# A gated recurrence: VectorE takes the x products out of PSUM, update gates run ahead of tanh, and the first half's scan of h ahead of the second half's sum of r

**Profile.** How to read it: one execution, slowest core, us unless ns; L and a number is a source line. 1 busy time by engine, 2 the same in 40 slices (tenths; PEclk the granted TensorE clock), 3 DMA queues, 4 the chain that set the end, 5 groups by cost and what they waited for, 6 DMA issues and landing times.

```text
span 1772.1 us, 211898 instructions
## 1 busy us (share of the span) xinstructions
PE 1697.1 (96%) x94336; PEld 1359.4 (77%) x94336; DVE 1174.3 (66%) x5144; ACT 910.5 (51%) x4749; POOL 694.7 (39%) x2699
## 2 busy tenths in 40 slices
PE   4999999999999999999999999999999999999997
PEld 2777777777777777777777777777777777777775
DVE  3666666666666666666666666666666666666665
ACT  2455555555555555555555555555555555555554
POOL 1334344333443433443343443334434434434433
PEclk8999999999999999999999999999999999999999
DMA  6111111111111111111111111111111111111111
GB/s 188 31 44 48 46 39 38 48 47 44 48 35 45 43 49 46 44 36 47 44 48 46 39 38 48 47 44 48 35 44 43 50 46 44 36 47 44 48 46 38
DMA packets 195513, 83.66 MB, mean 47 GB/s; under 512 B 123568, under 2 KB 194992, under 8 KB 195504
## 3 DMA queue, kind: packets, MB, share of 16 engines
q1 hardware_dynamic: 194448, 82.87, 17.3%
q10 hardware_dynamic: 1056, 0.67, 0.1%
HBM read 49.50 MB, written 33.95 MB: 47 GB/s over the span
## 4 chain that ended last, share of the span: by engine, by line
PE 59%; DVE 25%; issue 5%; POOL 4%; ACT 4%; DMA 1%; POOLq 1%; ACTq 0%; SPq 0%; DVEq 0%
PE ps L265 37%; PE ps L274 12%; PE ps L256 9%; DVE h L464 6%; DVE m_pre L450 5%; DVE turned_rm L439 5%; DVE turned_r L432 4%; DVE m_pre_parts L456 2%; DVE turned_m L435 2%; POOL y L552 2%; ACT m_by L362 2%; ACT h_by L369 2%; POOL h L542 2%; DVE turned_z L443 1%; POOL h L544 1%
## 5 line engine op out<-in xcount | busy, mean ns | idle before, releaser
L265 PE MATMUL ps<-wh,h 128*8 128x64 f32 x65536 | 1209.5, 220 | 56.9 <-DVE h L464 37.1
L265 PEld LDWEIGHTS ps<-wh,h 128*8 128x8 f32 x65536 | 960.3, 93 | 387.6 <-DVE h L464 327.0
L542 POOL TENSOR_TENSOR h<-h 128x16 f32<-128x16 f32 x1026 | 224.9, 219 | 985.1 <-DVE h L464 980.4
L274 PE MATMUL ps<-w_parts,h 128*24 128x128 bf16 x24576 | 531.8, 219 | 0.0
L274 PEld LDWEIGHTS ps<-w_parts,h 128*24 128x24 bf16 x24576 | 431.0, 121 | 0.0
L256 PE MATMUL ps<-wx,x_grp 128*32 128x384 f32 x4096 | 424.4, 486 | 0.0
L464 DVE TENSOR_TENSOR_SCAN h<-h_by,h 128x48 f32<-128x48 f32 x1024 | 258.8, 253 | 216.8 <-ACT h_by L369 216.8
L362 ACT ACTIVATE m_by<-turned_r 128x16 f32<-128x16 f32 x512 | 120.6, 236 | 504.7 <-DVE turned_r L432 504.7
L432 DVE STREAM_TRANSPOSE turned_r<-ps 128x64 f32<-128x64 f32 x512 | 127.9, 250 | 320.4 <-PE ps L265 212.6
L544 POOL TENSOR_TENSOR h<-h 128x16 f32<-128x16 f32 x1026 | 225.1, 219 | 80.4
L443 DVE STREAM_TRANSPOSE turned_z<-ps 128x64 f32<-128x64 f32 x1024 | 237.2, 232 | 2.6 <-PE ps L265 2.5
(11 more groups left out here) (32 smaller groups left out, 531.8 us busy)
## 6 DMA issues: line engine op xcount, KB each, us to landing
x_rows<-xs_biased SPq DMA_DIRECT2D x129, 192.0 KB, 1.9
ahead<-x_rows SPq DMA_DIRECT2D x516, 32.0 KB
ahead<-x_rows SPq DMA_DIRECT2D x1032, 8.0 KB
x_sb<-in_x SPq DMA_DIRECT2D x34, 256.0 KB, 3.1
x_grp<-in_x SPq DMA_DIRECT2D x516, 16.0 KB, 1.7
out_h<-y SPq DMA_DIRECT2D x32, 256.0 KB, 2.7
wx<-in_w_x SPq DMA_DIRECT2D x4, 768.0 KB, 9.7
wh<-in_w_h SPq DMA_DIRECT2D x4, 512.0 KB, 7.3
```

What stands on the lines that cost most here:

```text
L265: mm = pe.matmul(ps[Q * j:Q * j + B, bank, 0:W], h_of(s - 1, k), wh[:, k, j, at:at + W], start=False, stop=(k == KC - 1), skip_group_check ...
L274: mm = pe.matmul(ps[Q * j:Q * j + PARTS * B, RM_BANK, 0:2 * W], parts_of(s - 1, k), w_parts[:, k, part, j], start=False, stop=(k == KC - 1 ...
L542: pool.tensor_tensor(mid(1, s, o), mid(0, s, o), mid_top(0, s, o), ALU.subtract).then_inc(left_once[o], 1)
```

**Old kernel.**

| what | value |
|---|---|
| time, median of 3 runs | 1776.34 us (1775.48 to 1777.22) |
| the profiled execution: time, span | 1774.11 us, 1772.1 us |
| granted TensorE clock, mean | 0.993 |
| PE busy | 1697.1 us (96%) |
| DVE, ACT, POOL busy | 1174.3 us (66%), 910.5 us (51%), 694.7 us (39%) |
| chain of waits by engine | PE 59%, DVE 25%, issue 5%, POOL 4%, ACT 4% |
| DVE waiting for `y` of GpSimd ahead of the transpose of r | 107.8 us, 127 times |
| ScalarE's copy of the x products, 384 columns, x128 | 467 to 475 ns each |

**Computes.**

```python
def step(h, x_t):                       # 512 steps, batch 8, width 512, float32
    fused = sigmoid(concatenate([x_t, h], -1) @ w_W + w_b)
    r, z = split(fused, 2, axis=-1)
    m = x_t @ wx_W + wx_b + r * (h @ wh_W + wh_b)
    h_new = z * h + (1.0 - z) * tanh(m)
    return h_new, h_new
_, hs = scan(step, h0, swapaxes(x, 0, 1))
return x + swapaxes(hs, 0, 1)
```

**Change tried.** VectorE adds the bias to the x products right from PSUM after the last scan of each fourth step; ScalarE's copy and GpSimd's addition of 384 columns go, and so do the tile `xs` and the semaphore `x_taken`. VectorE's wait for `y_added` comes at each even step, for a sum that lies two steps further back. On ScalarE, `update(o)` is issued ahead of `new(o, s)` (tanh) in both halves. On VectorE, `mix_h(0)` is issued ahead of `sum_r`. The transposed m and r are laid out with the chunk outside and the batch inside (`(c b)` where it was `(b c)`), and tanh reads in that order. SyncE's first relay of `ahead` moves into the loop.

```diff
-                act.activation(m_by[:, :, 1].rearrange("p (b c) -> p c b", c=HC), turned_r[:, :, 0:B], ACT.Sigmoid)\
+                act.activation(m_by[:, :, 1].rearrange("p (c b) -> p c b", b=B), turned_r[:, :, 0:B], ACT.Sigmoid)\
...
-                n_twice = h[:, (s - 1) % RING, o, 1:1 + REGION].rearrange("p (i w) -> p i w", w=TRI)[:, :, 0::2]
-                pre = (m_pre[:, :, 1], m_pre_parts[:, :, PARTS])[o]
-                act.activation(n_twice, pre.unsqueeze(2).to_broadcast([P, HB, 2]), ACT.Tanh)\
+                n_twice = h[:, (s - 1) % RING, o, 1:1 + REGION].rearrange("p (b c w) -> p c b w", c=HC, w=TRI)[:, :, :, 0::2]
+                pre = (m_pre[:, :, 1], m_pre_parts[:, :, PARTS])[o].rearrange("p (c b) -> p c b", b=B)
+                act.activation(n_twice, pre.unsqueeze(3).to_broadcast([P, HC, B, 2]), ACT.Tanh)\
...
                 reset_first()
+                act.wait_ge(z_turned[0], nxt)
+                update(0)
                 act.wait_ge(m_pre_ready[0], nxt)
                 new(0, s)
-                act.wait_ge(z_turned[0], nxt)
-                update(0)
...
                 put_rm(slot, t)
+                act.wait_ge(z_turned[1], nxt)
+                update(1)
                 act.wait_ge(m_pre_ready[1], nxt)
                 new(1, s)
-                act.wait_ge(z_turned[1], nxt)
-                update(1)
                 put_z(slot, t)
-                if s % RING == RING - 1:
-                    act.wait_ge(x_product, held(act, i * PER_BLOCK + (s // RING + 3)))
-                    act.wait_ge(x_biased, held(act, i * PER_BLOCK + (s // RING + 2)))
-                    take_x()
...
-                return dve.transpose(turned_m.rearrange("p g (b c) w -> p c g w b", c=HC),
+                return dve.transpose(turned_m.rearrange("p g (c b) w -> p c g w b", b=B),
...
-                return dve.transpose(turned_rm.rearrange("p g (b c) w -> p g c w b", c=HC),
-                                     ps[:, RM_BANK, 0:2 * W].rearrange("p (g c q) -> p g c q", g=2, q=Q))
+                return dve.transpose(turned_rm.rearrange("p g (c b) w -> p (g c) w b", b=B),
+                                     ps[:, RM_BANK, 0:2 * W].rearrange("p (c q) -> p c q", q=Q))
...
-                if s % RING == 0:
-                    dve.wait_ge(y_added, held(dve, t0 + (s + STEPS)))
+                if s % 2 == 0:
+                    dve.wait_ge(y_added, held(dve, t0 + (s + STEPS - RING + 2)))
                 turn_r().then_inc(r_turned, 1)
...
                 turn_rm().then_inc(rm_turned, 1)
+                mix_h(0, s, nxt)
                 dve.wait_ge(rm_turned, nxt)
                 sum_r().then_inc(r_summed, 1)
-                mix_h(0, s, nxt)
...
                 mix_h(1, s, nxt)
+                if s % RING == RING - 1:
+                    g = s // RING
+                    dve.wait_ge(x_product, held(dve, i * PER_BLOCK + (g + 3)))
+                    dve.wait_ge(ahead_loaded[(g + 1) % SLOTS],
+                                held(dve, (i * (PER_BLOCK // SLOTS) + ((g + 1) // SLOTS + 1)) * LANDED))
+                    add_bias(X_BANK)
...
-                    if s % RING == RING - 1:
-                        g = s // RING
-                        pool.wait_ge(x_taken, held(pool, i * PER_BLOCK + (g + 3)))
-                        pool.wait_ge(ahead_loaded[(g + 1) % SLOTS],
-                                     held(pool, (i * (PER_BLOCK // SLOTS) + ((g + 1) // SLOTS + 1)) * LANDED))
-                        add_bias()
```

More of the change, by code:

```diff
@@ L81, in build @@
         bias_x = sb("bias_x", [P, COLS])
-        xs = sb("xs", [P, COLS])
         xs_biased = sb("xs_biased", [P, COLS])
@@ L164, in build @@
         x_used = [sem(f"x_used{k}") for k in range(KC - 1)]
-        x_taken = sem("x_taken")
         x_biased = sem("x_biased")
@@ L218, in _ @@
             sp.dma_start(x_sb[:, :, TOK:2 * TOK], x_flat[:, :, TOK:2 * TOK]).then_inc(x_loaded, 16)
-            sp.wait_ge(x_biased, 2)
-            sp.wait_ge(ahead_loaded[0], LANDED)
-            put_ahead(sp, 1, 2 * 16)
             with sp.Fori(0, BLOCKS) as i:
@@ L226, in _ @@
                 sp.dma_start(x_sb[:, :, cols], x_flat[:, :, cols]).then_inc(x_loaded, 16)
+                sp.wait_ge(x_biased, sp.snap(i * PER_BLOCK + 2))
+                put_ahead(sp, 1, sp.snap((i * PER_BLOCK + 2) * 16))
                 for g in range(PER_BLOCK):
@@ L236, in _ @@
                         load_x_grp(k, grp_cols)
-                    sp.wait_ge(x_biased, sp.snap(i * PER_BLOCK + (g + 3)))
-                    put_ahead(sp, g % SLOTS, sp.snap((i * PER_BLOCK + (g + 3)) * 16))
+                    if g < PER_BLOCK - 1:
+                        sp.wait_ge(x_biased, sp.snap(i * PER_BLOCK + (g + 3)))
+                        put_ahead(sp, g % SLOTS, sp.snap((i * PER_BLOCK + (g + 3)) * 16))
                 sp.wait_ge(y_added, sp.snap(i * STEPS + 2 * STEPS))
@@ L247, in _ @@
             for slot in range(SLOTS):
-                sp.wait_ge(ahead_loaded[slot], (GROUPS // SLOTS + 1) * LANDED)
+                sp.wait_ge(ahead_loaded[slot], (GROUPS // SLOTS + 1 - slot) * LANDED)
             sp.wait_ge(y_stored, 16 * (BLOCKS + 2))
@@ L340, in _ @@
                     if s == 0:
-                        pe.wait_ge(x_taken, taken)
+                        pe.wait_ge(x_biased, taken)
                     last = x_products(s, x_grp[:, s, :])
@@ L356, in put_z @@
                 act.activation(ps[:, Z_BANK[1], 0:W], ahead[:, slot, t, at:at + W], ACT.Copy).then_inc(z_ahead, 1)
-            def take_x():
-                return act.activation(xs[:, :], ps[:, X_BANK, 0:COLS], ACT.Copy).then_inc(x_taken, 1)
             def reset_first():
-                act.activation(m_by[:, :, 1].rearrange("p (b c) -> p c b", c=HC), turned_r[:, :, 0:B], ACT.Sigmoid)\
+                act.activation(m_by[:, :, 1].rearrange("p (c b) -> p c b", b=B), turned_r[:, :, 0:B], ACT.Sigmoid)\
                     .then_inc(r_ready[0], 1)
@@ L460, in mix_h @@
             def mix_h(o, s, nxt):
+                dve.wait_ge(tanh_ready[o], nxt)
                 dve.wait_ge(z_ready[o], nxt)
-                dve.wait_ge(tanh_ready[o], nxt)
                 dve.tensor_tensor_scan(h[:, s % RING, o, 0:REGION], h_by[:, o].rearrange("p i w -> p (i w)"),
@@ L466, in mix_h, with add_bias, step @@
                     .then_inc(h_ready[o], 1)
-            def step(t0, s):
+            def add_bias(bank):
+                dve.tensor_tensor(xs_biased[:, :], ps[:, bank, 0:COLS], bias_x[:, :], ALU.add).then_inc(x_biased, 1)
+            def step(i, t0, s):
                 nxt = held(dve, t0 + (s + 1))
                 dve.wait_ge(r_done, nxt)
-                if s % RING == 0:
-                    dve.wait_ge(y_added, held(dve, t0 + (s + STEPS)))
+                if s % 2 == 0:
+                    dve.wait_ge(y_added, held(dve, t0 + (s + STEPS - RING + 2)))
                 turn_r().then_inc(r_turned, 1)
@@ L515, in _ @@
             dve.wait_ge(bias_x_loaded, 16)
-            add_bias(0)
+            dve.wait_ge(x_product, 1)
+            add_bias(X_BANK)
             for k in range(KC):
@@ L526, in _ @@
                 dve.tensor_tensor(w_rest[:, k], w_rest[:, k], w_parts[:, k, 1], ALU.subtract).then_inc(rest_twice, 1)
-            dve.wait_ge(x_left, 16)
-            add_bias(1)
+            dve.wait_ge(x_product, 2)
+            dve.wait_ge(ahead_loaded[0], LANDED)
+            add_bias(X_BANK + 1)
             with nc.Fori(0, BLOCKS, engines=(mybir.EngineType.DVE,), hint_back_edge=True) as i:
@@ L531, in _ @@
                 for s in range(STEPS):
-                    step(t0, s)
+                    step(i, t0, s)
         @block.gpsimd
         def _(pool):
-            def add_bias():
-                pool.tensor_tensor(xs_biased[:, :], xs[:, :], bias_x[:, :], ALU.add).then_inc(x_biased, 1)
             def part(o, s, after):
```

**Effect.** The edit saved 3.2% of the run time.

The changed kernel takes 1718.64 us, median of 4 runs (1717.43 to 1718.91), where the kernel before took 1776.03 us beside it. The ratio is 0.9675, with a 95% interval of 0.9658 to 0.9691: 57.4 us less. The span of its profiled execution is 1715.7 us (before 1772.1), at a granted clock of 0.995.

What follows compares the result with a forecast made beforehand. It took the loop through the second half of h to set the pace, though PE is busy nearly throughout; 127 x (0.47 + 0.08) = 70 us off 1776 gives 1706 us, range 1682 to 1732.

Steps and rivals of the forecast that it cites:

- The late step: One step per group of four: 0.31 us for VectorE's y wait plus 0.16 for GpSimd's addition, 0.47 us, all regained.
- VectorE's own addition of the bias fits in the idle time: On VectorE: the addition should cost about ScalarE's copy, 0.47 us, and fit into 0.54 us of idle time.
- the way to a slower kernel: VectorE's addition collides with GpSimd's two subtractions, sum-of-r delay exceeds gate saving; about 1783 us; slower by over 0.2%: chance 0.03.
- The two new orders cancel: In every step: gate order saves about 0.13 us, the delayed sum of r costs 0.12 or so; net about 0.02.
- The gates ahead of tanh: On ScalarE: second half's scan of h can start some 0.03 us behind tanh, saving about 0.13 us a step.
- the sum delayed by 0.12 us: On VectorE: the first scan of h, now ahead of the sum of r, delays it by 0.12 us or so.
- 0.08 us a group: Net gain of the two new orders over a group of four steps, at about 0.02 us a step.
- The new wait for y should never bind: VectorE's moved wait asks for a sum two steps older, so it should never bind.

**Why the prediction was near, and where its steps missed.**

The prediction was 1706 us, in a range of 1682 to 1732, for the measured 1718.6. The kernel before took 1776.0.

**The main cause.** The gain of 57 us comes from GpSimd no longer adding the bias. With ScalarE's copy and GpSimd's addition put back alone, the kernel took 1775.3 us, as long as before. Of the 57 us, 20 also need VectorE's wait for y to be moved: with the addition gone but the old wait put back, the kernel took 1739.0 us. The addition of 128 x 384 values occupies GpSimd for 1.01 us at the head of each group of four steps; VectorE's scan of m, with two inputs in SBUF, starts meanwhile and ends only 0.08 us behind it, after 0.70 us for 0.23. tanh and VectorE's own next instructions come later with it, and the step takes 3.75 us for 3.27; in step 4 of each block of 16, which a transfer makes late in the changed kernel (below), it is 3.75 for 3.47. 96 x 0.48 + 32 x 0.28 = 55 us. VectorE's own addition reads the products from PSUM, takes 0.56 us in a gap where it had nothing to do, and leaves the next transpose on time.

**The late step was sized right and split wrongly.** The first step of each group of four was late in the kernel before. The prediction gave 0.47 us to it and said that all of it comes back; it went from 3.70 to 3.27 us, 0.43. But it put 0.31 of that down to VectorE's wait for GpSimd's y and 0.16 to the long addition. No row gives the 0.16: in the kernel before the late step's scan of m takes 0.47 us where others take 0.23, which is 0.24 more, and it starts 0.22 us late and not 0.31 (0.55 us behind the transpose of r, in other steps 0.64). The runs show 0.24 for the wait alone (1739.0 us with the wait put back alone, 20 us more) and 0.48 for the addition alone. They don't add: the addition follows y on GpSimd, and a scan that waits for the end of the addition gets there at the same time whether or not the transposes ahead of it waited for y. In the kernel before, with that wait, and in the kernel that took 1775.3 us, without it, the scan of m ended 0.08 us behind the addition, and the transpose behind it (of the second half's r and m, called rm) started 2.05 us behind the last scan of h. So in the kernel before the wait for y was hidden behind the addition; moving it while the addition stays should bring next to nothing. That is inferred from the kernel that took 1775.3 us, which has the moved wait and the addition, but the rest of the change too; the old kernel with that wait alone moved was not run.

**VectorE's own addition of the bias fits in the idle time: right,** though its price was taken from ScalarE's copy (0.47 us) and was 0.56. That it might collide with GpSimd's two subtractions, the way to a slower kernel, did not happen: they took 0.22 us each as before, beside an addition with a single input in SBUF. The Trainium skill, SBUF — State Buffer, section "Who interferes with whom", has VectorE's instructions with at most one SBUF input, outside the modes that use both of its ports, free of this contention; the trace agrees, with 0.22 us for each subtraction.

**The two new orders cancel: right as a sum, 0.02 us forecast for each step.** ScalarE makes the update gates ahead of tanh, and VectorE makes the first half's scan of h ahead of the sum of r. With both old orders (and the old order of VectorE's two waits) put back the kernel took 1715.8 us, so together they bring nothing that can be measured. Singly they are large. The gates ahead of tanh save 0.11 us a step where 0.13 was forecast: with the sum of r first, and VectorE's waits in the order that fits, the kernel took 1715.8 us with tanh first and 1676.8 with the gates first, 39 us less, and its ordinary steps 3.25 and 3.14 us.

With the sum of r made first again, and all else changed, the kernel took 1676.8 us, 42 us less: steps of 3.14 us for 3.23 to 3.28. So the half of the change that puts the first half's scan of h ahead of the sum of r costs 42 us, since the loop through the second half of h waits for the sum and TensorE doesn't need the first half's h earlier. TensorE being busy for 98% of the span did not stand in the way of these 42 us.

The forecast had the sum delayed by 0.12 us; it came 0.09 us later (0.55 us behind the start of the transpose of rm for 0.46), but the second scan of m behind it also took 0.34 us for 0.30. That scan has two inputs in SBUF, and here it meets one of GpSimd's two subtractions: in the median it ends 0.14 us behind the subtraction that runs when it starts, and it starts with 0.20 us of that subtraction left, where it was 0.16 with the sum first. In the 17 of 512 steps in which no subtraction ran it took 0.29 us. So the collision that the prediction feared for VectorE's addition is there, at another instruction and for 0.04 us.

**The steps that missed, and made it 13 us slower than forecast.** "0.08 us a group" for the ordinary steps did not come. Odd steps went from 3.25 to 3.23, but each step with s % 4 == 2 went from 3.25 to 3.28: there VectorE now has a second wait ahead of the transpose of r, for a y that is long there, and it sat idle 0.63 us before that transpose in place of 0.54. With that wait left out of these steps they took 3.24. "The new wait for y should never bind" was true and yet it costs. By these numbers it is about 128 x 0.04 = 5 us, and the steps with s % 4 == 0 have the same wait. Nor did the prediction look at the relay of the x products, which SyncE sends by way of DRAM: put ahead of the first group's work and behind a store and a load of 256 KB each, it made ScalarE wait in 26 of 32 blocks, some 0.2 us a block or 7 us; and the change left out the last relay, after which the execution ended, 6.9 us less. With the relay put back alone the kernel took 1718.8 us, the same, with both effects gone.

In sum: 128 x 0.43 = 55 us gained in the late steps and 256 x 0.02 = 5 in the odd steps, 128 x 0.03 = 4 lost in the steps with s % 4 == 2 and 7 at the relay, 7 gained at the end and 1 at the start, which makes 57; the forecast was 60 for the late steps and 10 for all others.

**What the change also did, in one swapped pair of lines.** The diff ahead of the prediction leaves these lines out:

```diff
+                dve.wait_ge(tanh_ready[o], nxt)
                 dve.wait_ge(z_ready[o], nxt)
-                dve.wait_ge(tanh_ready[o], nxt)
```

VectorE's two waits ahead of the scan of h changed places, with tanh's now first. With them swapped back alone the kernel took 1782.1 us, 63 us more, and slower than the kernel before. The forecast didn't price this line: it took for granted that a scan starts 0.03 us behind what came last. That was so only because the waits were turned together with the gates.

What stays open: why the place of a wait matters, which no run here shows; what the order of gates and tanh is worth with the scan of h ahead of the sum and the waits in their fitting order, which wasn't run (with the waits as changed and tanh first it took 1888.4 us); and the new layouts alone (the transpose of rm took 427 ns for 401, that of m 234 for 298), also not run.

**What to carry to other kernels.**

When one engine is late for two reasons in a row, undo them one at a time: a wait that the profile names may be covered by a later, longer block, and only the last one counts. Work on GpSimd that reads SBUF should be kept away from VectorE's instructions with two SBUF inputs on the critical loop, or given to VectorE from PSUM in a gap. What is issued ahead of the instruction that the loop waits for can delay it even when it looks free: one scan put ahead of one sum moved the sum by 0.09 us, made it meet GpSimd's work, and cost 42 us. Where an instruction waits for two engines, look at which of the two waits comes last, and test both orders.

**What the runs showed of the hardware.**

- A scan on VectorE with two inputs in SBUF that starts during GpSimd's 1.01 us addition ended 0.07 to 0.10 us behind it, in each of 127 groups of the kernel before and of the kernel with the addition put back (in the median 0.47 and 0.70 us for 0.23), while transposes from PSUM run beside it with their usual 0.22 to 0.25 us. The longer second scan of m met GpSimd's subtraction of 0.22 us and took 0.34 or 0.30 us, by how much of the subtraction was left when it started, and 0.29 where none ran.
- Of VectorE's two waits ahead of one scan, the one written first may come last at 0.03 to 0.04 us from release to start; if the one written second comes last it is 0.10 to 0.11 us. The two pairs of kernels that differ in nothing else are 35 us (1751.2 and 1715.8) and 63 us apart (1782.1 and 1718.6).
- A wait that is long satisfied still costs: ahead of the transpose of r, with a value computed anew from the loop's register, 0.09 us more of idle time (0.63 for 0.54). So the rule of the point above isn't general, as there the wait written first was the last to come. No run separates the second wait from the computing of its value.
- VectorE's addition of 128 x 384 float32 values with one input in PSUM took 0.56 us, ScalarE's copy of the same values 0.47, GpSimd's addition from SBUF 1.01.
